# A selective-scan stage: B and C of two batches convolved together, two copies moved to ScalarE, the opening rearranged, and the masked B·C product left in PSUM

## The chip, the cores and the metric

The kernel runs on the 8 cores of one Trainium2 chip, as one launch. All cores run the same program. The metric is the device time of the slowest core in microseconds, and its median over the runs.

## The reference

The program is a stack of ten small layers on a tensor of 8 batches x 512 tokens x 128 features. The change touches one of them, a selective scan. What it computes, for each batch (L = 512, 8 heads of 32, state 16):

```python
zxbcdt = u @ W_in.T                       # z0, x0, (unused), xBC = x|B|C, dt
dt  = softplus(zxbcdt[..., -8:] + dt_bias);  A = -exp(A_log)
xBC = silu(causal_conv(xBC, conv_w, 4 taps) + conv_b)
x, Bm, Cm = xBC[..., :256], xBC[..., 256:272], xBC[..., 272:288]
h_t = exp(dt_t * A) * h_(t-1) + dt_t * x_t * B_t ;  y_t = h_t . C_t + D * x_t
y = layernorm(y);  y = sigmoid(y @ W_gate.T + b_gate) * y
out = concat([silu(z0) * x0, y]) @ W_out.T
```

## The kernel before

Every core computes the first recurrent layer and this scan for all 8 batches; later layers run on the core's own batch. `mamba_scan` is one block in which each engine has its own program, written out by hand; semaphores are the only order between engines, and within an engine the order is that of the code.

The **opening** (`rates` on ACT, POOL and DVE, `RATES` on PE) serves all batches at once. DVE and POOL normalise 32 tiles of 128 tokens (L1807), PE turns them in 8 groups of four (L1837), ACT copies each group to `XT` (L1986). PE projects batch 0 (`project`, L1890; one item of `ITEMS` is 48 or 128 features by 512 tokens, and one fp32 product is two PE instructions) and the raw rates (L1827). Then comes a chain over all tokens: softplus on DVE with an Exp and a Ln on ACT (L2177 to L2190, L1998, L2000), running sums on PE (L1856, L1858), their exponentials on ACT (L2004, L2005), a split of the sums in three bf16 parts on DVE (L2201 to L2206), 32 transposes of them on PE (L1866, four parts of eight), and four copies to `cumT` (ACT L2012, DVE L2211).

The **scan** goes over the batches b = 0..7 in chunks c = 0..3 of 128 tokens, numbered ci = 4b + c. For each chunk PE turns x and B and multiplies B by C (`chunk_front`, L1908 to L1910, into bank 2 + ci % 2), forms differences of the running sums (`chunk_differences`, L1918, L1921), turns the finished output of the chunk before (`chunk_turn`, L1949), reads the old state and adds to it (`chunk_back`, L1934, L1935), and mixes inside the chunk (L1942). ACT copies the turned chunk to `xt` (L2061) and takes the Exp of the differences into `Eb` (L2068). POOL weighs `xt` (L2111, L2112) and fades the state (L2118). DVE masks B times C by a triangle (`triangle`, L2236), multiplies it into `Eb` (`mix`, L2246), advances the state (`advance`: L2260 and L2262, for c = 0 a copy, L2264), adds the skip (`skip`, L2272) and finishes the output (`finish`: L2282, for c = 0 a copy, L2284). L1942 of a chunk waits for `mixed` and for `y_used`, the finish of the chunk before.

While batch b is scanned, batch n = b + 1 is prepared: PE projects bc (B and C) and xs0 after chunk 0, xs1 after chunk 1, z0 and z1 after chunk 3, x0 and x1 after the front of the next batch; ACT takes the first tap of the convolution (L2026, L2031) and later the Silu (L2036 to L2052), DVE (`other_tap`, L2224) and POOL (L2124) add the other taps. For bc that is one ACT and three DVE instructions of 48 partitions per batch.

Of the kernel before, what the change touches and what calls it, by code (L numbers as in the profile page):

```python
# [13 lines left out]
P = 128  # L14
# [1707 lines left out]
def mamba_scan(env):  # L1722
# [4 lines left out]
    with ExitStack() as ctx:  # L1727
# [3 lines left out]
        bct = sb("bct", [P, 2, P])  # L1731
# [6 lines left out]
        sel32 = spare[:, 2 * MH * P:3 * MH * P]  # L1738
# [24 lines left out]
        triangled = sem("triangled")  # L1763
# [26 lines left out]
        ITEMS = [("bc", 0, 48), ("xs", 0, P), ("xs", 1, P), ("z0", 0, P), ("z0", 1, P), ("x0", 0, P), ("x0", 1, P)]  # L1790
# [8 lines left out]
        EARLY_ROWS = {3: 2, 4: 3, 6: 4}  # L1799

# [13 lines left out]
        @block.sync  # L1814
        def _(sp):

            sp.wait_ge(x_turned, 6)
            sp.dma_start(sel32[:, :], env["s_in"]).then_inc(slanded, 16)

        @block.tensor  # L1820
        def _(pe):
            def turned_rows():
# [6 lines left out]

                for g in range(G):  # L1830
# [22 lines left out]
            def cumulative_sums():  # L1853

                pe.wait_ge(steps, 8)
# [4 lines left out]
            def turn_sums():  # L1860

                pe.wait_ge(steps, 14)
                pe.wait_ge(cs_cleared, 1)
                for q in range(4):
                    for c in range(8):
                        mm = pe.transpose(banks[2 + q].bitcast(BF16)[0:96, c * P:(c + 1) * P], cs[:, q * 8 + c, :], idb[:, :])  # L1866
                    mm.then_inc(cum_turned, 1)

            def sums_copied():
                pe.wait_ge(prep, 2)  # L1870
                pe.wait_ge(cum_copied, 1)
                pe.wait_ge(cum_cleared, 1)

            RATES = [turned_rows, cumulative_sums, turn_sums, sums_copied]

            def project(b, v, k):
# [3 lines left out]
                if b == 0:  # L1880
                    if k in (4, 5):
                        pe.wait_ge(p1_dve, k - 3)
                    elif k == 6:
                        pe.wait_ge(p1_act, 5)
                elif k < 4:
# [3 lines left out]
                a = WL[name][0] + m * P  # L1889
                pe.matmul(bank_of(b, k)[0:rows, :], env["W"][:, a:a + rows], XT[:, bass.ds(b * N, N)],  # L1890
                          start=True, stop=True).then_inc(p1_full, 1)

            def chunk_front(b, u, c):
# [7 lines left out]
                if ci == 0:  # L1901

                    pe.wait_ge(rest_copied, 3)
# [48 lines left out]
            def one(b, u, scan, proj):  # L1952
# [15 lines left out]
                if proj:  # L1968
                    chunk_front(b + 1, v, 0)
# [8 lines left out]
        def _(act):  # L1978
            act.sem_inc(decay, 1)

            def rates():
# [14 lines left out]
                wide_input(0, 1)  # L1996
                act.wait_ge(steps, 3)
                act.activation(ry, rt, ACT.Exp).then_inc(act_done, 1)  # L1998
                act.wait_ge(steps, 4)
                act.activation(rln, ru, ACT.Ln).then_inc(act_done, 1)  # L2000

            def decays():
                act.wait_ge(cum_sums, 2)
                act.activation(flat(ecum[:, :, :]), banks[1][:, 0:NT * MH], ACT.Exp).then_inc(act_done, 1)  # L2004
                act.activation(flat(etot[:, :, :]), banks[4][:, 0:NT * MH], ACT.Exp).then_inc(act_done, 1)  # L2005
                act.wait_ge(steps, 10)
# [9 lines left out]
            def first_tap(b, v, k):  # L2016

                rows = ITEMS[k][2]
                act.wait_ge(p1_full, b * 7 + k + 1)
                i = (k - 1) % 3  # L2020
# [12 lines left out]

            def small_inputs(n):
                act.wait_ge(taps, n * 6 + 3)
                act.activation(BT[:, n % 2, :], acc[0:16, 2, :], ACT.Silu).then_inc(conv_ready, 1)  # L2036
                act.activation(CT[:, n % 2, :], acc[32:48, 2, :], ACT.Silu).then_inc(conv_ready, 1)
# [60 lines left out]
        def _(pool):  # L2098
# [27 lines left out]
            def rates():  # L2126

                pool.wait_ge(small, 5)
# [25 lines left out]
        def _(dve):  # L2154
# [11 lines left out]
            def rates():  # L2166
# [12 lines left out]
                step(dve.tensor_scalar(ra, rx, -1.0, None, ALU.mult))  # L2179
                step(dve.tensor_tensor(rt, rx, ra, ALU.min))  # L2180
                dve.wait_ge(act_done, 2)
                step(dve.tensor_scalar(ru, ry, 1.0, None, ALU.add))
                step(dve.tensor_scalar(ra, ru, -1.0, None, ALU.add))
                step(dve.tensor_tensor(ra, ry, ra, ALU.subtract))
                dve.wait_ge(act_done, 3)
                dve.tensor_tensor(ra, ra, rln, ALU.add).then_inc(logged, 1)
                dve.wait_ge(logged, 1)
                step(dve.scalar_tensor_tensor(dt[:, :, :], rx, 0.0, ra, ALU.max, ALU.add))
                dve.wait_ge(act_done, 1)
                step(dve.scalar_tensor_tensor(ra, dt[:, :, :], -1.0, ea[:, :].unsqueeze(1).to_broadcast(sh), ALU.mult, ALU.mult))  # L2190

            def select_rows():
                dve.wait_ge(slanded, 16)
                dve.tensor_copy(sel[:, :], sel32[:, :]).then_inc(prep, 1)
                dve.tensor_scalar(nsel[:, :], sel32[:, :], -1.0, None, ALU.mult).then_inc(prep, 1)

            def sums():

                select_rows()
                dve.wait_ge(act_done, 5)  # L2200
                step(dve.tensor_copy(flat(rcum), banks[1][:, 0:NT * MH]))  # L2201
                step(dve.tensor_tensor(flat(rt), banks[4][:, 0:NT * MH], flat(rcum), ALU.subtract))
                step(dve.tensor_copy(cs[:, :, 0:MH], rcum))
                step(dve.tensor_tensor(rcum, rcum, cs[:, :, 0:MH], ALU.subtract))
                step(dve.tensor_copy(cs[:, :, 32:32 + MH], rcum))
                step(dve.tensor_tensor(cs[:, :, 64:64 + MH], rcum, cs[:, :, 32:32 + MH], ALU.subtract))  # L2206
# [8 lines left out]
            def other_tap(b, v, k, j):  # L2215

                rows = ITEMS[k][2]
# [359 lines left out]
```

## Time and profile before

| | |
|---|---|
| median of the runs | 808.56 us |
| the profiled execution | 809.34 us |
| its slowest core, first to last instruction | 807.6 us (core 2; the others 801.3 to 806.7) |
| scan stage on core 2 (from L232 of this stage to that of the next) | 96.0 to 314.0 us |
| granted clock of PE, mean of the span | 0.873 |

Times in the rows below are microseconds from the span's start on core 2. PE is the matmul engine, PEld its weight loads, DVE the vector engine, ACT the scalar engine, POOL the general one; L-numbers are lines of the kernel before. The clock of PE is given as a share of 2.4 GHz, and 0.50 is its other level, 1.2 GHz.

### The profile page before, as it was taken

What the parts mean: (1) busy time and instruction counts of PE and PEld (TensorE: products, weight loads), DVE (VectorE), ACT (ScalarE), POOL (GpSimd) and SP (SyncE); (2) the same over time, 40 slices, a digit from 0 to 9 for tenths busy, and PEclk for the clock granted to TensorE, in tenths of its full rate; (3) what the DMA queues carried; (4) which work ended last, traced back from release to release, by engine and by line L of the source; (5) the groups of instructions that cost most, each with busy time, mean ns of one, the idle gap of its engine ahead of it and who ended that gap; (6) DMA issues with size and microseconds to landing.
All of it is one profiled execution on the core that took longest, in us unless ns stands there. A gap on an engine that the chain in (4) does not pass through costs nothing. (4 is left out here: it accounts for less than half of the span.)

```text
span 807.6 us, 10749 instructions; the slowest of 8 cores (801.3 to 807.6 us)
## 1 busy us (share of the span) xinstructions
PE 630.4 (78%) x3551; PEld 376.2 (47%) x3585; DVE 536.7 (66%) x1478; ACT 355.0 (44%) x590; POOL 222.3 (28%) x289
## 2 busy tenths in 40 slices
PE   0899696999999996999797877998495525578975
PEld 0786364444444443777686453222253302343433
DVE  4566857788887887452686668881676767557623
ACT  1354473667666663433354332366222243132451
POOL 0300152554544562534752151000011303200000
PEclk9999887999999996999899796699697656577998
DMA  9200000000000000000300001100000000002000
GB/s 254 75 1 1 0 27 1 2 1 1 1 2 1 1 1 2 1 1 1 104 1 0 2 1 38 32 1 1 1 0 1 0 0 0 0 9 62 2 1 14
DMA packets 5727, 13.06 MB, mean 16 GB/s; under 512 B 1352, under 2 KB 4264, under 8 KB 5288
## 3 DMA queue, kind: packets, MB, share of 16 engines
q1 hardware_dynamic: 5240, 9.38, 3.8%
q10 hardware_dynamic: 432, 2.99, 1.4%
q8 instruction: 29, 0.48, 0.2%
q14 instruction: 26, 0.21, 0.1%
HBM read 9.25 MB, written 0.26 MB: 12 GB/s over the span
## 5 line engine op out<-in xcount | busy, mean ns | idle before, releaser
L1623 DVE TENSOR_REDUCE a_mx<-PS 128x1 f32<-128x512 f32 (+3 forms) x128 | 67.8, 583 | 21.0 <-PE PS L1453 12.7
L1563 ACT ACTIVATE a_Pb<-PS 128x1024 f32<-128x1024 f32 (+3 forms) x64 | 52.8, 866 | 58.7 <-PE PS L1488 29.9
L1890 PE MATMUL PS<-XT,W 128*128 128x512 f32 (+1 forms) x112 | 63.8, 682 | 0.0
L458 ACT ACTIVATE r_gates<-PS,W 128x256 f32<-128x256 f32 x96 | 40.9, 473 | 47.1 <-PE PS L415 45.0
L409 PE MATMUL PS<-XT,W 128*128 128x256 f32 x192 | 49.6, 397 | 1.7 <-DMA own_slot<-own 1.7
L415 PE MATMUL PS<-r_c,W 128*128 128x256 f32 x192 | 48.0, 387 | 0.0
L1451 PE MATMUL PS<-Ks,Qs 128*128 128x512 bf16 (+3 forms) x120 | 42.8, 401 | 6.2 <-DVE a_mx L1623 3.7
L2246 DVE SCALAR_TENSOR_TENSOR XN<-XN,ms_bct 128x1024 f32<-128x1024 f32 x32 | 41.2, 1289 | 3.6
L409 PEld LDWEIGHTS PS<-XT,W 128*128 128x128 f32 x192 | 37.9, 199 | 7.7 <-DMA own_slot<-own 2.1
L2068 ACT ACTIVATE XN<-PS 128x1024 f32<-128x1024 f32 x32 | 32.9, 1029 | 17.8 <-PE PS L1921 17.7
L415 PEld LDWEIGHTS PS<-r_c,W 128*128 128x128 f32 x192 | 36.8, 197 | 4.9
L319 DVE SCALAR_TENSOR_TENSOR X<-PS,X 128x512 f32<-128x512 f32 x16 | 11.0, 689 | 41.9 <-PE PS L304 38.4
L2111 POOL TENSOR_TENSOR ms_xw<-ms_xt,mb_ws 128x256 f32<-128x256 f32 x32 | 21.3, 665 | 62.7 <-ACT ms_xt L2061 62.7
L1486 PE MATMUL PS<-Qs,Ks 128*128 128x512 bf16 (+3 forms) x123 | 34.0, 352 | 5.4 <-DMA Qs<-a_mT 3.5
L526 DVE TENSOR_TENSOR r_tmp<-r_gates,r_c 128x256 f32<-128x256 f32 x32 | 17.6, 551 | 29.3 <-ACT r_gates L458 28.8
L2224 DVE SCALAR_TENSOR_TENSOR ms_acc<-PS,W,ms_acc 48x511 f32<-48x511 f32 (+5 forms) x48 | 35.6, 741 | 1.4 <-ACT ms_acc L2026 0.4
L289 PE MATMUL PS<-W,own_XN 128*128 128x128 f32 x28 | 9.4, 467 | 32.0 <-DVE own_XN L261 27.3
L396 PE MATMUL PS<-W,XN 128*128 128x128 f32 x64 | 11.1, 311 | 26.7 <-DVE XN L367 26.7
L1451 PEld LDWEIGHTS PS<-Ks,Qs 128*128 128x128 bf16 x128 | 12.5, 103 | 41.4 <-DVE a_mx L1623 31.6
L2426 POOL TENSOR_TENSOR mo_gy<-mo_gt,mo_nT 128x512 f32<-128x512 f32 x16 | 20.3, 1270 | 38.8 <-ACT mo_gt L2408 38.8
L2461 PE MATMUL PS<-mo_nT,W 128*128 128x512 f32 x64 | 30.7, 626 | 0.1
L1502 PE MATMUL PS<-a_Pb,Va 128*32 128x512 f32 (+3 forms) x256 | 29.0, 525 | 0.4 <-ACT a_Pb L1563 0.4
(405 smaller groups left out, 1552.6 us busy)
## 6 DMA issues: line engine op xcount, KB each, us to landing
W<-w ACTq DMA_DIRECT2D x1, 1900.0 KB, 17.7
W<-w SPq DMA_DIRECT2D x1, 1900.0 KB, 21.5
WE<-e SPq DMA_DIRECT2D x1, 1536.0 KB, 9.5
X<-x SPq DMA_DIRECT2D x2, 512.0 KB, 8.7
X<-x ACTq DMA_DIRECT2D x2, 512.0 KB, 9.0
Qs<-a_qparts SPq DMA_DIRECT2D x12, 80.0 KB
Ks<-a_kparts SPq DMA_DIRECT2D x12, 80.0 KB
r_w_raw<-q SPq DMA_DIRECT2D x1, 560.0 KB, 7.8
```

What stands on the lines that cost most here:

```text
L409: pe.matmul(banks[3 * h_ + k][:, 0:HALF], w(wx), rows, start=True, stop=False)
L415: pe.matmul(banks[3 * h_ + k][:, 0:HALF], w(u), c[:, h_, :], start=False, stop=True).then_inc(sums_ready, 1)
L458: act.activation(gates[:, h_, k, :], banks[3 * h_ + k][:, 0:HALF], fn, bias=w(b)).then_inc(gate_ready, 1)
L1451: mm = pe.matmul(bank[:, 0:cols], Qs[:, h, qt * P:(qt + 1) * P], Ks[:, h, 0:cols], start=True, stop=not causal)
L1486: mm = pe.matmul(bank[:, q0:N], Ks[:, h, kt * P:(kt + 1) * P], Qs[:, h, q0:N], start=True, stop=not causal)
L1563: act.activation(Pb[:, kt % 2, 2 * pair:2 * pair + 2, q0:N], PS[:, 2 * pair:2 * pair + 2, q0:N], ACT.Exp).then_inc(exped, 1)
L1623: take(kind, n, lambda bank: dve.tensor_reduce(mx[:, g % 2, qt * JH + j:qt * JH + j + 1], bank[:, 0:cols], AX_X, ALU.max))
L1890: pe.matmul(bank_of(b, k)[0:rows, :], env["W"][:, a:a + rows], XT[:, bass.ds(b * N, N)], start=True, stop=True).then_inc(p1_full, 1)
L2068: act.activation(Eb[:, ci % 2, :, :].rearrange("p (q h) t -> p q (h t)", q=2), PS[:, 0:2, :], ACT.Exp).then_inc(decay, 1)
L2224: dve.scalar_tensor_tensor(acc[0:rows, i, j:N], bank[0:rows, 0:N - j], w("convw", rows)[:, i * DCONV + 3 - j:i * DCONV + 4 - j], acc[0:row ...
L2246: dve.scalar_tensor_tensor(Eb[:, p, :, :], Eb[:, p, :, :], 1.0, bct[:, p, :].unsqueeze(1).to_broadcast([P, MH, P]), ALU.min, ALU.mult).the ...
L2461: mm = pe.matmul(banks[2 + m], env["W"][:, a:a + P], nT[:, u, k, :], start=(k == 0), stop=(k == 1))
```

## The change

- **B and C of two batches.** `bc` now gives 64 rows. In even batches PE makes two products into one bank, that batch's in partitions 0 to 63 and the next batch's in 64 to 127; ACT's first tap and DVE's three other taps then run once over 128 partitions, with the tap weights doubled in a new tile `cwbc`, which POOL fills with four small copies at the start. In odd batches project, first tap and other taps of bc only move semaphores.
- **First copies.** The two copies of DVE for c = 0 (`H`, L2264, and `Y`, L2284) become ACT instructions, `first_state` behind the Exp of chunk 1 and `first_y` ahead of the Exp of chunk 2.
- **Triangle.** `bct` is gone: DVE masks B times C in place in its PSUM bank, and `mix` reads it there.
- **Opening.** PE runs 12 products of the identity ahead of the first transposes; batch 0's projections wait for two copied groups, not one. DVE's softplus chain is shorter by two instructions. The selection matrices (`sel`, `nsel`) load into another part of XN, two groups earlier, and are made ahead of the softplus chain. The split of the sums waits for the first product alone, and PE turns two parts, then forms the differences of chunk 0, then turns the other two; the wait for the DVE copies moves from the front of chunk 0 to that of chunk 1.

```diff
-        bct = sb("bct", [P, 2, P])
+        cwbc = sb("cwbc", [P, DCONV + 1])
-        sel32 = spare[:, 2 * MH * P:3 * MH * P]
+        sel32 = spare[:, MH * P:2 * MH * P]
-        ITEMS = [("bc", 0, 48), ...
+        ITEMS = [("bc", 0, 64), ...
-            sp.wait_ge(x_turned, 6)
+            sp.wait_ge(x_turned, 4)
@@ PE @@
+        AWAITING_NORM = 12
+                for _ in range(AWAITING_NORM):
+                    pe.matmul(banks[5][:, 0:P], w("ident"), w("ident"), start=True, stop=True)
-                        pe.wait_ge(x_copied, 1)
+                        pe.wait_ge(x_copied, 2)
-                pe.wait_ge(steps, 14)
+                pe.wait_ge(steps, 12)
                 pe.wait_ge(cs_cleared, 1)
-                for q in range(4): ...
+                turn_part(0)
+                turn_part(1)
+            def turn_rest():
+                pe.wait_ge(steps, 13)
+                turn_part(2)
+                turn_part(3)
+                if k == 0 and b % 2:
+                    pe.sem_inc(p1_full, 1)
+                    return
+                if k == 0:
+                    pe.matmul(bank_of(b, k)[64:64 + rows, :], env["W"][:, a:a + rows], XT[:, bass.ds((b + 1) * N, N)], ...)
                 pe.matmul(bank_of(b, k)[0:rows, :], env["W"][:, a:a + rows], XT[:, bass.ds(b * N, N)], ...)
-                if ci == 0:
+                if ci == 1:
                     pe.wait_ge(rest_copied, 3)
                 if proj:
+                    if not scan:
+                        turn_rest()
                     chunk_front(b + 1, v, 0)
@@ ACT @@
+            def first_state(b):
+                act.wait_ge(s_sums, b * 4 + 1)
+                act.activation(H[:, :], banks[5][0:16, 0:DI], ACT.Copy).then_inc(state, 1)
+            def first_y(b):
+                act.wait_ge(y_sums, b * 4 + 1)
+                act.activation(Y[:, b * 4, :], banks[4][:, DI:2 * DI], ACT.Copy).then_inc(y_used, 1)
                     if scan and c < TPG - 1:
                         chunk_inputs(ci)
+                    if scan and c == 1:
+                        first_y(b)
                     if scan and c < TPG - 1 or proj and c == TPG - 1:
                         chunk_decay(ci)
+                    if scan and c == 0:
+                        first_state(b)
@@ DVE @@
+                dve.wait_ge(slanded, 16)
+                dve.tensor_copy(sel[:, :], sel32[:, :]).then_inc(prep, 1)
+                dve.tensor_scalar(nsel[:, :], sel32[:, :], -1.0, None, ALU.mult).then_inc(prep, 1)
                 dve.wait_ge(raw, 1)
-                dve.wait_ge(act_done, 5)
+                dve.wait_ge(cum_sums, 1)
+                if k == 0 and b % 2:
+                    dve.sem_inc(taps, 1)
+                    ...
+                    return
-                dve.tensor_tensor(bct[:, p, :], banks[2 + p][:, DI + 16:DI + 16 + P], w("tri"), ALU.mult).then_inc(triangled, 1)
+                bc = banks[2 + p][:, DI + 16:DI + 16 + P]
+                dve.tensor_tensor(bc, bc, w("tri"), ALU.mult).then_inc(triangled, 1)
-                dve.scalar_tensor_tensor(Eb[:, p, :, :], Eb[:, p, :, :], 1.0, bct[:, p, :].unsqueeze(1)...
+                dve.scalar_tensor_tensor(Eb[:, p, :, :], Eb[:, p, :, :], 1.0, banks[2 + p][:, DI + 16:DI + 16 + P].unsqueeze(1)...
```

## Rows read from the trace of the kernel before

**Rows 1.** Windows: busy us by engine in a stretch; then PEclk, DMA share, GB/s.
```profile
105.00:117.00 12.00, 11.73 (x89) 9.97 (x88) 5.45 (x7) 10.87 (x18) 6.27 (x4) 1.00 0.14 44
123.00:131.00 8.00, 4.76 (x32) 3.86 (x33) 4.53 (x11) 2.10 (x4) 0.00 (x0) 0.50 0.00 1
152.00:155.00 3.00, 3.00 (x20) 1.25 (x13) 2.39 (x10) 2.58 (x5) 1.08 (x1) 0.58 0.00 0
181.00:203.00 22.00, 20.35 (x158) 10.50 (x159) 19.14 (x44) 15.38 (x22) 11.34 (x15) 1.00 0.00 1
```
**Rows 2.** Timeline: start, length, engine, line; in brackets idle before and releaser. One batch.
```profile
161.12 0.65 PE L1942 MATMUL PS<-XN,ms_xdt 128*32 128x128 f32 x16
161.70 2.12 PE L1890 MATMUL PS<-XT,W 128*48 128x512 f32 x4
166.27 0.60 PE L1935 MATMUL PS<-ms_xw,ms_xt 128*16 128x256 f32 x2
175.98 0.64 PE L1942 MATMUL PS<-XN,ms_xdt 128*32 128x128 f32 x16 [1.15 <-DVE mb_Y L2282]
...
161.12 0.41 DVE L2264 COPY ms_H<-PS 16x256 f32<-16x256 f32 x1
161.84 0.61 DVE L2272 SCALAR_TENSOR_TENSOR ms_yT<-ms_xc,W,PS 128x128 f32<-128x128 f32 x2 [0.31 <-PE PS L1942]
163.90 2.29 DVE L2224 SCALAR_TENSOR_TENSOR ms_acc<-PS,W,ms_acc 48x511 f32<-48x511 f32 x3
166.33 0.42 DVE L2284 COPY mb_Y<-PS 128x256 f32<-128x256 f32 x1
166.91 0.42 DVE L2260 TENSOR_TENSOR ms_t<-PS,mb_ecum 128x256 f32<-128x256 f32 x1 [0.16 <-PE PS L1935]
...
183.63 0.41 DVE L2264 COPY ms_H<-PS 16x256 f32<-16x256 f32 x1
...
168.54 0.78 ACT L2026 ACTIVATE ms_acc<-PS,W 128x512 f32<-128x512 f32 x1 [1.93 <-PE PS L1890]
```
**Rows 3.** Timeline of the opening, first part.
```profile
96.01 0.18 DVE L232 TENSOR_SCALAR ms_ve<-MV 128x32 f32<-128x32 f32 x1 [0.60 <-PEq L341]
98.63 1.96 PE L1837 MATMUL PS<-W,XN 128*128 128x128 f32 x8 [6.17 <-DVE XN L1807]
100.52 3.95 PE L1890 MATMUL PS<-XT,W 128*48 128x512 f32 x4
105.10 0.60 ACT L1986 ACTIVATE XT<-PS 128x512 f32<-128x512 f32 x1 [3.88 <-PE PS L1837]
119.08 0.42 ACT L1998 ACTIVATE mb_Y<-mb_Y 128x256 f32<-128x256 f32 x1
```
**Rows 4.** Timeline of the opening, second part.
```profile
122.73 1.22 PE L1856 MATMUL PS<-mb_Y,W 128*128 128x256 f32 x2 [2.78 <-DVE mb_Y L2190]
125.53 0.42 DVE L2201 COPY mb_Y<-PS 128x256 f32<-128x256 f32 x1 [1.53 <-ACT mb_etot L2005]
128.04 3.65 PE L1866 MATMUL PS<-mb_idb,mb_Y 128*96 128x128 bf16 x32 [3.24 <-DVE mb_Y L2206]
131.72 0.69 DVE L2211 COPY mb_cumT<-PS 96x1024 bf16<-96x1024 bf16 x1 [0.17 <-PE PS L1866]
136.49 0.39 PE L1935 MATMUL PS<-ms_xw,ms_xt 128*16 128x256 f32 x1 [1.18 <-POOL ms_xdt L2112]
```
**Rows 5.** DMA issues: queue, KB each, median us from issue to landing.
```profile
XN<-s SPq DMA_DIRECT2D x1, 512.0 KB, 3.4
```
**Rows 6.** Two lines of the kernel: duration ns min/median/max, first and last start.
```profile
L2246 DVE SCALAR_TENSOR_TENSOR XN<-XN,ms_bct x32: 1224/1226/1461, 134.6 to 307.6; 128x1024 f32<-128x1024 f32 x32
L2112 POOL TENSOR_TENSOR ms_xdt<-ms_xt,mb_dt x32: 608/615/1596, 134.8 to 305.6; 128x256 f32<-128x256 f32 x32
```
**Rows 7.** Timeline of PE: projections of z0 and z1 in two batches.
```profile
152.35 3.68 PE L1890 MATMUL PS<-XT,W 128*128 128x512 f32 x4
176.56 1.98 PE L1890 MATMUL PS<-XT,W 128*128 128x512 f32 x4
```

More of the change, by code:

```diff
@@ L1860, in turn_sums, with turn_part @@
             def turn_sums():
-                pe.wait_ge(steps, 14)
+                pe.wait_ge(steps, 12)
                 pe.wait_ge(cs_cleared, 1)
[L1864 to L1867, printed above, removed]
+                turn_part(0)
+                turn_part(1)
+            def turn_part(q):
+                for c in range(8):
+                    mm = pe.transpose(banks[2 + q].bitcast(BF16)[0:96, c * P:(c + 1) * P], cs[:, q * 8 + c, :], idb[:, :])
+                mm.then_inc(cum_turned, 1)
             def sums_copied():
@@ L1996, in rates @@
                 wide_input(0, 1)
+                act.wait_ge(steps, 2)
+                act.activation(ry, rt, ACT.Exp).then_inc(act_done, 1)
                 act.wait_ge(steps, 3)
-                act.activation(ry, rt, ACT.Exp).then_inc(act_done, 1)
-                act.wait_ge(steps, 4)
                 act.activation(rln, ru, ACT.Ln).then_inc(act_done, 1)
@@ L2003, in decays @@
                 act.wait_ge(cum_sums, 2)
+                act.activation(flat(etot[:, :, :]), banks[4][:, 0:NT * MH], ACT.Exp).then_inc(act_done, 1)
+                act.wait_ge(steps, 8)
                 act.activation(flat(ecum[:, :, :]), banks[1][:, 0:NT * MH], ACT.Exp).then_inc(act_done, 1)
-                act.activation(flat(etot[:, :, :]), banks[4][:, 0:NT * MH], ACT.Exp).then_inc(act_done, 1)
-                act.wait_ge(steps, 10)
+                act.wait_ge(steps, 13)
                 act.activation(ry, rt, ACT.Exp).then_inc(act_done, 1)
@@ L2016, in first_tap @@
             def first_tap(b, v, k):
-                rows = ITEMS[k][2]
                 act.wait_ge(p1_full, b * 7 + k + 1)
+                if k == 0:
+                    if b % 2:
+                        act.sem_inc(p1_act, 1)
+                    else:
+                        if b:
+                            act.wait_ge(conv_ready, b * 4)
+                        act.wait_ge(cw_copied, 4)
+                        act.activation(acc[:, 2, :], bank_of(b, 0), ACT.Identity, bias=cwbc[:, DCONV:DCONV + 1],
+                                       scale=cwbc[:, 3:4]).then_inc(p1_act, 1)
+                    return
+                rows = P
                 i = (k - 1) % 3
@@ L2185, in rates @@
+                step(dve.scalar_tensor_tensor(ra, rx, 0.0, ra, ALU.max, ALU.subtract))
                 dve.wait_ge(act_done, 3)
[L2186 to L2189, printed above, removed]
+                step(dve.tensor_tensor(dt[:, :, :], ra, rln, ALU.add))
                 step(dve.scalar_tensor_tensor(ra, dt[:, :, :], -1.0, ea[:, :].unsqueeze(1).to_broadcast(sh), ALU.mult, ALU.mult))
[L2192 to L2195, printed above, removed]
@@ L2215, in other_tap @@
             def other_tap(b, v, k, j):
-                rows = ITEMS[k][2]
+                rows = P
                 i = (k - 1) % 3
@@ L2278, in finish @@
                 own = banks[4][:, DI:2 * DI]
-                dve.wait_ge(y_sums, ci + 1)
                 if c:
+                    dve.wait_ge(y_sums, ci + 1)
                     dve.wait_ge(carried, b * 3 + c)
                     dve.tensor_tensor(row(Y, ci), own, t1[:, :], ALU.add).then_inc(y_used, 1)
-                else:
-                    dve.tensor_copy(row(Y, ci), own).then_inc(y_used, 1)
             def measure(first, n):
```

52 lines of the change are left out of this document (32 added, 20 removed).

## The prediction

> **What bounds the kernel now.** I read the windows first, to see which engine is full in which stretch [rows 1]. In the opening from 105 to 117 us PE is busy for 11.73 of 12 us and ACT for 10.87. From 123 to 131 no engine is full and PE is at a granted clock of 0.50, its lower level: a chain of short steps. In a steady stretch of the scan, 181 to 203, PE has 20.35 of 22 us and DVE 19.14, so a busy share alone cannot say which of the two sets the pace. The timeline of one batch can [rows 2]. A batch takes 183.63 - 161.12 = 22.5 us. PE runs without a gap from the mixing of chunk 0 (161.12) through bc and xs0 (161.70, 2.12 us) to the state sums of chunk 1 (166.27 to 166.87). In that part DVE waits for PE twice: its skip waits 0.31 us, although a copy to H stands ahead of it, and L2260 waits 0.16 us, although a copy to Y stands ahead of it. So **up to chunk 1, PE sets the pace**. After that DVE has no gap until the finish of chunk 2, for which PE waits 1.15 us (175.98): there DVE sets it. Third, ACT: it is idle for 1.93 us before the first tap of xs1 (168.54).
>
> **B and C of two batches, odd n.** DVE loses three taps (2.29 us with their gaps [rows 2]) and ACT one. While n = 1, 3, 5, 7 is prepared, PE loses the bc product, which is half of the 2.12 us for bc and xs0 [rows 2]: 1.06 us, on the path that sets the pace. All that follows must be ready earlier too. DVE mixes chunk 1 by about 164.0 (it has no taps behind that now) and would next be needed at 165.8. On ACT the xs0 tap moves up by as much as PE does. So I take -1.06 in full, four times: **-4.2 us**. If something on ACT held it back, 0.
>
> **Even n.** The second product writes partitions 64 to 127 of the same bank. Does it run beside the first? L1942 is the nearest row: 16 instructions of 128 columns on 32-wide output strips take 0.65 us [rows 2], where the two instructions of a full-width product take 1.06 us for 512 columns each, 0.13 per 128; 16 of those one behind another would need 2.1 us. Strips next to each other overlap there, so I take 0. The other end is +1.06 each for n = 2, 4, 6 and for batch 0 in the opening, +4.2 us.
>
> **The copies for H and Y.** They cost DVE 0.41 and 0.42 us a batch [rows 2], and buy nothing: ahead of both DVE would only wait longer for PE. On ACT they are hidden in the 1.93 us. Queued behind `first_y`, which waits for PE's turn of chunk 0, are the Exp of chunk 2 and the xs1 tap; the Exp ends some 0.65 us later (the wait for the turn, then a copy of 0.4), and mix of chunk 2 comes over 1 us after that. H, behind the Exp of chunk 1, is ready near 163.1 instead of 161.5; POOL's fade and PE's state product of chunk 1, just ahead of 166.27, have time for it. Without that cover each copy would cost 0.4 us a batch. I take 0.
>
> **Triangle in PSUM.** A DVE instruction that writes PSUM is not in the trace; one that reads it is. From L2260 (256 columns, PSUM, 0.42) to `mix` (1024 columns, SBUF alone, 1.226 [rows 6]) a straight line gives 0.69 for 511 columns; the PSUM taps have 0.76 each, with gaps [rows 2]. So a PSUM operand costs between 0 and 0.07 us; I take 0 for mask and mix. The upper end, on the four instructions of chunks 2 and 3, where DVE sets the pace, is 0.28 a batch, 2 us in all. The Trainium skill, "VectorE: DVE Perf Modes", the section on the TRN2 errata, speaks against this edit: it gives a PSUM source 120 fixed cycles where an SBUF source has 58. By that the sum would be about 2 us higher, which is the same as the upper end.
>
> The gain is contention. `mix` is 1.226 us in the median and 1.461 at most, and POOL's L2112 is 0.615 and 1.596 at most, when the two overlap [rows 6]. The Trainium skill, "SBUF — State Buffer", "Who interferes with whom", says that a DVE instruction with two SBUF inputs shuts out a GpSimd one that reads SBUF; with one of them in PSUM it would not, and the long ones here agree. POOL is not waited for in the scan. The mix of chunk 3 is, so the 1.15 us stall loses up to 1.461 - 1.226 = 0.23 us. But ACT is the next to be late: its chain of Exp, table load and four Silu ends just as PE reaches the front of the next batch. I take -0.1 a batch, **-0.7 us** in seven (0 to -1.6).
>
> **Opening, first part.** PE enters the block about when DVE does, 96.0 [rows 3]. 24 instructions of the identity at 0.245 us each (3.95 us for 4 x 512 columns at the lower level [rows 3]) would end at 101.9. After its idle times here the engine worked at half clock from 98.63 until after 104 and from 128.04 to about 132; if the identity products, begun at 96.0, are granted the full clock at 100 at the earliest, they end between 100.9 and 101.9. I take 101.2: 2.6 us later than the transposes start now. After it the clock is full: both groups turned and copied by ACT need 1.9 us, bc and xs0 2.12 instead of 3.95, the third group 0.65, so ACT's third copy starts at 101.2 + 4.65 = 105.85 instead of 105.10 [rows 3], and ACT is nearly full from there on: **+0.75 us** (+0.45 to +1.5). POOL's four copies are hidden behind the identity products: at the 0.6 us of a short POOL instruction [rows 6] they delay its first tile by some 0.8 us, and the tiles of two groups are ready before 101. The step that softplus saves ahead of the Exp at 119.08 [rows 3] brings nothing, as that Exp waits for ACT's own table load.
>
> **Opening, second part.** Behind the Ln one DVE step of 0.42 us and its gap go, so the first sums start at 122.73 - 0.46 = 122.27 and end 1.22 later [rows 4]. DVE now goes on from there, 123.55, instead of 125.53; its six steps take 2.51 us now (to 128.04), one of them, 0.46 with its gap, moves behind the others, so they end at 125.6 and turning starts there: -2.4. The first eight turns (a quarter of 3.65 us) and ACT's copy of about 1 us are through near 127.75. Then the differences of chunk 0 go, 2048 columns, and sixteen more turns, 2048 columns again: 1.8 us each at half clock (4096 columns took 3.65 [rows 4]), 0.9 at full. DVE's last copy, now 131.72 [rows 4], starts at 131.5 or 131.0; the two gate products and the first mix, all DVE, follow it as now. But today PE then waits for POOL's L2112, stretched by that mix, until 136.49 [rows 4]; this stretch falls away. L1942 of chunk 0 starts at 135.35 or 134.9 instead of 136.6, and the skip behind it, which no longer has H ahead of it, gains up to 0.3 more: **-1.6 us** (-1.3 to -1.9). `sel` is asked for two groups earlier, near 107, and lands 3.4 us later [rows 5], while DVE idles until 117: no cost; were it late, DVE's softplus would wait.
>
> **Sum.** -4.2 + 0 + 0 - 0.7 + 0.75 - 1.6 = -5.8 us. The profiled execution has 809.34 us, 0.78 above the median of the runs: 803.5 by its own time, **802.8 us** by the median.
>
> **Rivals.**
> - *The two bc products run one after the other.* For: each is 64 wide, twice the strip of L1942. Four times 1.06: -5.8 + 4.2, 807.0 us.
> - *ACT holds back the odd batches.* `first_state` and `first_y` stand in its queue ahead of the xs0 tap and of an Exp, and then the 1.06 of PE is idle time. Against: the 1.93 us. Sum -1.6: 807.0 us.
> - *DVE sets the pace everywhere.* For: 19.14 of 22 us busy [rows 1]. Then each odd n gives 2.29 + 0.83 + gaps = 3.2 us and each even one 0.93: 12.8 + 2.8, with 1.6 for the mix and 0.85 net from the opening about -18: 790.6 us. Against: its two waits for PE, which the copies do not fill.
> - *Slower: the clock falls more often.* Behind the 1.15 us stall the clock stood at 0.58 in one batch [rows 1], and z0 and z1 then took 3.68 us instead of 1.98 [rows 7]: 1.70 us. On core 2 this happened in two of seven batches. Less PE work could let it fall in all: five times 1.70 = 8.5, 811.3 us. From the fourth additional fall the kernel is slower than before. Against: the stall itself gets shorter, and if both falls go, -3.4.
>
> **How the numbers follow.** 60% for my forecast; with no fall left and the lower ends its range reaches to about 798.0, with the upper ends to about 804.6. Products in turn 16%, ACT 6%: both at 807.0. More falls 11%, DVE 7%. The range 798.0 to 807.5 holds the first three, 82%. Only the DVE case lies more than 2% (about what a measurement of this kernel can tell from no change) below 808.56: faster 7%. None is over 2% above it; I leave 2% for what I do not see. Within 2%: 91%.
>
> **What would show it.** On the changed kernel's timeline, batches should alternate near 21.4 and 22.4 us from L1942 of chunk 0 to the next; where the second product is in turn, the longer ones have 23.5. bc and xs0 of an even n should stay near 2.1 us. DVE should wait longer ahead of the skip of chunk 0 and of L2260. POOL's L2112 should stay near 0.61 us, the mix near 1.23. ACT's third copy should start near 105.9 (if the identity products end by 99, my first part is wrong), L1942 of chunk 0 near 135. Falls show as z products near 3.7 us. I am wrong if the waits of PE for DVE shrink by whole microseconds a batch, or if ACT is idle nowhere ahead of the xs1 tap.

## The result and the profile after

The changed kernel takes **802.7 us** (median; 800.9 to 804.0) against 808.5 for the kernel before on the same chip, a ratio of 0.9923 with an interval of 0.9911 to 0.9936. By the bound of 2% that is no change, as forecast; the interval shows a gain of 0.6 to 0.9%. The forecast was 802.8 us, in a range of 798.0 to 807.5. In some executions some of the cores ran longer at a lower clock, and times here leave these out (with them the kernel before has 808.8); in the first run of two experiments below nearly all were such, in their later stages (838 us for the kernel before), so only the scan stage is read there, and both were run once more.

The profiled execution took 802.46 us; its slowest core is core 1, whose scan stage begins at 95.98, as that of core 2 did before (96.01), so times can be laid side by side. I split a core's span in three: the **opening** (from L232 of the stage to the first skip), the **scan** (from there to L232 of the next stage), and the rest of the kernel.

| slowest core | opening | scan | of it clock falls | rest | span |
|---|---|---|---|---|---|
| before, core 2 | 41.6 | 176.4 | 3.4 (two) | 589.6 | 807.6 |
| after, core 1 | 41.1 | 169.5 | 1.5 (one) | 590.1 | 800.7 |

A clock fall here is a stretch of the scan in which PE's granted clock is at 0.50 while it projects z0 and z1; it is counted by what that projection (a z product) takes above 1.98 us [rows 7]. The gain lies in the scan: 4.9 us of work and 1.9 us of falls. The rest of the kernel is outside the change; in one run it was 585.5 to 590.1 us on the eight cores, and which core is last changes from run to run.

The scan, on the timeline of PE (start, length; in brackets the idle time before, and its releaser):

```profile
157.68 0.64 PE L1962 MATMUL PS<-XN,ms_xdt 128*32 128x128 f32 x16
158.26 0.64 PE L1908 MATMUL PS<-XT,W 128*64 128x512 f32 x1
158.26 0.64 PE L1910 MATMUL PS<-XT,W 128*64 128x512 f32 x1
158.74 0.59 PE L1908 MATMUL PS<-XT,W 128*64 128x512 f32 x1
158.74 1.65 PE L1910 MATMUL PS<-XT,W 128*64 128x512 f32 x3
172.33 0.64 PE L1962 MATMUL PS<-XN,ms_xdt 128*32 128x128 f32 x16 [1.05 <-DVE mb_Y L2333]
172.91 1.98 PE L1910 MATMUL PS<-XT,W 128*128 128x512 f32 x4
180.03 0.64 PE L1962 MATMUL PS<-XN,ms_xdt 128*32 128x128 f32 x16
180.61 1.13 PE L1910 MATMUL PS<-XT,W 128*128 128x512 f32 x2
...
281.76 0.65 PE L1962 MATMUL PS<-XN,ms_xdt 128*32 128x128 f32 x16 [1.06 <-DVE mb_Y L2333]
282.34 3.44 PE L1910 MATMUL PS<-XT,W 128*128 128x512 f32 x4
```

The second bc product (L1908) and the first (L1910) run side by side: both start at 158.26, and bc and xs0 end at 160.39, 2.13 us after they began, as with one bc product [rows 2]. While n = 3 is prepared, only xs0 is left (180.61, 1.13 us). The stall ahead of chunk 3 is 1.05 us instead of 1.15. One z product met a fall (3.44).

DVE's t1 of chunk 1 (the first instruction of `advance`, once L2260, now L2313) marks the batches:

```profile
141.15 0.42 DVE L2313 TENSOR_TENSOR ms_t<-PS,mb_ecum 128x256 f32<-128x256 f32 x1 [1.96 <-PE PS L1955]
...
163.50 0.42 DVE L2313 TENSOR_TENSOR ms_t<-PS,mb_ecum 128x256 f32<-128x256 f32 x1 [0.70 <-PE PS L1955]
...
184.84 0.42 DVE L2313 TENSOR_TENSOR ms_t<-PS,mb_ecum 128x256 f32<-128x256 f32 x1 [1.91 <-PE PS L1955]
```

The first two periods are 22.35 and 21.34 us, the longer one with an even n in preparation, and DVE waits 1.96 or 0.70 us for PE where it waited 0.16 [rows 2]. The later odd n, 5 and 7, take 21.70 and 21.69. In each of the two DVE stands idle for 0.57 us instead of 0.21 at the end of the batch, once ahead of its second gate product (L2349) and once ahead of the finish of chunk 3 (L2333), on all eight cores alike, and PE then waits 0.36 us for that finish. For n = 5:

```profile
222.69 0.69 DVE L2349 TENSOR_TENSOR mb_mlp<-XN,PS 128x512 f32<-128x512 f32 x1 [0.57 <-DVE mb_mlp L2349]
224.07 0.64 PE L1962 MATMUL PS<-XN,ms_xdt 128*32 128x128 f32 x16 [0.36 <-DVE mb_Y L2333]
```

What holds DVE there the trace does not show. The kernel before has one such idle time, also at n = 5, with a period of 22.87 us where its others have 22.5.

Two views by source line, `mix` on DVE and the weighing of `xt` on POOL (ns, min/median/max, as [rows 6]):

```profile
L2299 DVE SCALAR_TENSOR_TENSOR XN<-XN,PS x32: 1220/1222/1223, 135.0 to 300.4; 128x1024 f32<-128x1024 f32 x32
```
```profile
L2158 POOL TENSOR_TENSOR ms_xdt<-ms_xt,mb_dt x32: 604/615/622, 134.2 to 297.5; 128x256 f32<-128x256 f32 x32
```

The long ones of both (1461 and 1596 before) are gone.

The opening, first part and second part, on the timeline of all engines (as [rows 3, 4]):

```profile
95.70 5.46 PE L1832 MATMUL PS<-W 128*128 128x128 f32 x24 [3.27 <-PEq L341]
100.96 1.46 PE L1840 MATMUL PS<-W,XN 128*128 128x128 f32 x8
105.77 0.60 ACT L2008 ACTIVATE XT<-PS 128x512 f32<-128x512 f32 x1 [2.66 <-PE PS L1840]
...
122.95 1.22 PE L1859 MATMUL PS<-mb_Y,W 128*128 128x256 f32 x2 [2.21 <-DVE mb_Y L2240]
124.27 0.42 DVE L2245 COPY mb_Y<-PS 128x256 f32<-128x256 f32 x1 [1.38 <-PE PS L1859]
126.33 1.94 PE L1872 MATMUL PS<-mb_idb,mb_Y 128*96 128x128 bf16 x16 [1.31 <-DVE mb_Y L2249]
130.23 1.91 PE L1872 MATMUL PS<-mb_idb,mb_Y 128*96 128x128 bf16 x16
131.32 0.69 DVE L2256 COPY mb_cumT<-PS 96x1024 bf16<-96x1024 bf16 x1 [2.33 <-PE PS L1872]
132.18 0.69 DVE L2256 COPY mb_cumT<-PS 96x1024 bf16<-96x1024 bf16 x1 [0.17 <-PE PS L1872]
134.98 1.22 DVE L2299 SCALAR_TENSOR_TENSOR XN<-XN,PS 128x1024 f32<-128x1024 f32 x1
136.34 0.64 PE L1962 MATMUL PS<-XN,ms_xdt 128*32 128x128 f32 x16 [0.88 <-DVE XN L2299]
137.05 0.61 DVE L2323 SCALAR_TENSOR_TENSOR ms_yT<-ms_xc,W,PS 128x128 f32<-128x128 f32 x2 [0.85 <-PE PS L1962]
```

The third copy starts 9.79 us after the stage began (9.09 before), the first sums come 0.25 us later than before, the first skip 0.54 us earlier. On core 0 of the same run the clock rose earlier: its third copy starts 8.21 us after the stage began, its first skip 39.1 us. PE's clock in the second part, by windows (columns as in [rows 1]):

```profile
124.00:128.00 4.00, 2.69 (x19) 1.97 (x17) 2.71 (x7) 1.63 (x4) 0.00 (x0) 0.50 0.00 0
128.00:132.00 4.00, 3.70 (x30) 2.96 (x29) 1.36 (x2) 1.49 (x2) 0.00 (x0) 0.50 0.03 6
```

### The profile page after: what moved, and what is told of

The parts are those of the page before. It is cut to its first block and busy times, and to the rows that moved or that the text cites. A ratio compares the mean times of both kernels' runs of the same rounds, so it can differ in the third digit from the quotient of the medians.

```text
span 800.7 us, 10846 instructions; the slowest of 8 cores (795.7 to 800.7 us)
## 1 busy us (share of the span) xinstructions
PE 635.7 (79%) x3609; PEld 381.6 (48%) x3609; DVE 519.0 (65%) x1448; ACT 355.7 (44%) x602; POOL 206.8 (26%) x293
## 5 line engine op out<-in xcount | busy, mean ns | idle before, releaser
L1910 PE MATMUL PS<-XT,W 128*128 128x512 f32 (+1 forms) x104 | 56.3, 650 | 0.0
L1451 PE MATMUL PS<-Ks,Qs 128*128 128x512 bf16 (+3 forms) x128 | 47.6, 421 | 5.2 <-DVE a_mx L1623 3.1
L2299 DVE SCALAR_TENSOR_TENSOR XN<-XN,PS 128x1024 f32<-128x1024 f32 x32 | 39.1, 1222 | 3.7
L1486 PE MATMUL PS<-Qs,Ks 128*128 128x512 bf16 (+3 forms) x128 | 36.2, 361 | 5.7 <-DMA Qs<-a_mT 4.9
L1962 PE MATMUL PS<-XN,ms_xdt 128*32 128x128 f32 x512 | 23.8, 279 | 10.0 <-DVE mb_Y L2333 8.4
```

The lines of the kernel that those rows point to most:

```text
L1451: mm = pe.matmul(bank[:, 0:cols], Qs[:, h, qt * P:(qt + 1) * P], Ks[:, h, 0:cols], start=True, stop=not causal)
L1486: mm = pe.matmul(bank[:, q0:N], Ks[:, h, kt * P:(kt + 1) * P], Qs[:, h, q0:N], start=True, stop=not causal)
L2299: dve.scalar_tensor_tensor(Eb[:, p, :, :], Eb[:, p, :, :], 1.0, banks[2 + p][:, DI + 16:DI + 16 + P].unsqueeze(1).to_broadcast([P, MH, P]) ...
```

## The experiments

My theory: the scan's gain is bc's PE time, the triangle gives a little, the copies nothing; and the falls follow PE's stall ahead of chunk 3. Rivals: DVE sets the pace; ACT or the products in turn hold back the bc edit; the clock, not the edits, makes the difference. In the table, time and ratio are of all undisturbed executions, the other columns of the eight cores of the profiled one (of the two kernels that were run twice, the second run). `bc_alone` is the kernel before with the bc edit alone. The others are the changed kernel with one edit: bc for each batch again (`bc_each`), the masked product back in SBUF (`tri_sbuf`), the first copies back on DVE (`first_dve`), 6 or no identity products in the opening (`norm6`, `norm0`), PE's stall ahead of chunk 3 filled (`fill`), DVE's gate products earlier (`gates`), PE's waits in the second part of the opening filled (`warm`). "Scan" leaves out what a z product took above 1.98 us; "falls" counts z products over 2.6 us per core.

| kernel | time, us | ratio to before | opening | scan | falls |
|---|---|---|---|---|---|
| before | 808.5 | 1 | 41.1 to 41.7 | 173.0 to 173.6 | 2 on five cores, 1 on two, 0 on one |
| after | 802.7 | 0.9923 (0.9911 to 0.9936) | 39.1 to 41.1 | 167.8 to 168.1 | 1 on all |
| bc_alone | 807.6 | 0.9981 (0.9965 to 0.9997) | 41.9 to 42.5; one 51.7 | 168.4 to 168.5 | 0 on all |
| bc_each | 805.7 | 0.9944 (0.9924 to 0.9965) | 37.9 to 41.0 | 171.4 to 172.4 | 1 on five, 3, 5, 0 on others |
| tri_sbuf | 803.5 | 0.9918 (0.9895 to 0.9941) | 37.9 to 41.3 | 168.4 to 169.0 | 0 to 4 |
| first_dve | 799.4 | 0.9864 (0.9831 to 0.9896) | 37.9 to 41.0 | 168.0 to 168.6 | 0 on five, 1 on three |
| norm6 | 804.3 | 0.9934 (0.9911 to 0.9957) | 38.3 to 41.1 | 167.9 to 168.1 | 1 on six, 0 on two |
| norm0 | 805.8 | 0.9964 (0.9950 to 0.9978) | 40.9 to 41.2; three 45.3 | 167.8 to 168.1 | 1 on five, 0 on three |
| fill | 801.0 | 0.9886 (0.9863 to 0.9909) | 40.1 to 41.1 | 167.9 to 168.4 | 0 on all |
| gates | 801.4 | 0.9887 (0.9863 to 0.9910) | 36.8 to 40.0 | 168.0 to 168.4 | 0 on five, 1 to 2 on three |
| warm | 799.4 | 0.9871 (0.9851 to 0.9892) | 37.4 to 38.7 | 167.8 to 168.3 | 1 on all |
| fill, gates, warm | 798.1 | 0.9868 (0.9853 to 0.9883) | 37.1 to 37.8 | 167.9 to 168.5 | 0 on all |

### B and C: one part alone, and that part undone

The kernel before, with only the bc products and taps of two batches together:

```diff
-                        pe.wait_ge(x_copied, 1)
+                        pe.wait_ge(x_copied, 2)
...
+                if k == 0 and b % 2:
+                    pe.sem_inc(p1_full, 1)
+                    return
...
+                if k == 0:
+                    pe.matmul(bank_of(b, k)[64:64 + rows, :], ..., XT[:, bass.ds((b + 1) * N, N)], ...)
...
```

> The kernel before, with the products, first taps and other taps of B and C of two batches together and nothing else. The prediction's term: -4.2 us (4 x 1.06 in odd n, even n 0), 804.6 against 808.8. By what undoing it cost (3.2 us), 805.6. Rival 'products in turn': no change, 808.8. Rival 'DVE sets the pace everywhere': more than -9, under 800. One more or one fewer fall of the clock shifts any of these by 1.7 us on the core that has it.

The scan went from 173.1 to 168.4 us, by 4.7 (medians of the eight cores), and all falls were gone: stages of 210.4 to 211.0 us on seven cores. DVE's t1 of chunk 1 shows the two periods, 22.53 and 21.54:

```profile
141.31 0.42 DVE L2293 TENSOR_TENSOR ms_t<-PS,mb_ecum 128x256 f32<-128x256 f32 x1 [0.73 <-PE PS L1944]
...
163.84 0.42 DVE L2293 TENSOR_TENSOR ms_t<-PS,mb_ecum 128x256 f32<-128x256 f32 x1 [0.16 <-PE PS L1944]
...
185.38 0.42 DVE L2293 TENSOR_TENSOR ms_t<-PS,mb_ecum 128x256 f32<-128x256 f32 x1 [0.74 <-PE PS L1944]
```

Still the time came out at 807.6, which no theory had, for one core of eight was 8 us behind the others (spans of two cores):

```profile
core 0: 796.8 us, clock 0.874
...
core 6: 805.6 us, clock 0.869
```

Windows of that core, then of core 0, in the same stretch of the opening:

```profile
104.00:110.00 6.00, 6.00 (x26) 5.27 (x25) 4.06 (x6) 2.53 (x4) 2.50 (x1) 0.50 0.00 0
110.00:116.00 6.00, 6.00 (x22) 4.45 (x21) 0.82 (x2) 3.23 (x6) 1.26 (x1) 0.50 0.00 0
```
```profile
104.00:110.00 6.00, 6.00 (x43) 4.89 (x42) 4.44 (x6) 4.28 (x8) 2.88 (x1) 0.98 0.00 0
```

PE has no gap in this stretch on either core, but on core 6 it stays at 1.2 GHz until 130.2 (26 instructions where core 0 has 43); on core 0 the clock was up from 104.2, 9.3 us after its stage began. In each of the eight runs at least one core ended at 805.5 us or later, while most ended at 795 to 801. So the bc edit alone shows 1.4 us of its 4.7 in the time (807.6 against 809.0 for the kernel before on that chip); in the profiled execution the rest is lost on the core with the late clock. On the other seven the opening is 41.9 to 42.5 us instead of 41.1 to 41.7: the edit makes batch 0's products wait for two copied groups too.

The other way round, the changed kernel with bc for each batch again:

```diff
-        ITEMS = [("bc", 0, 64), ...
+        ITEMS = [("bc", 0, 48), ...
...
-                if k == 0 and b % 2:
-                    pe.sem_inc(p1_full, 1)
-                    return
...
```

> The changed kernel, but B and C are projected and tapped for each batch again (48 partitions); all the rest stays. Theory (PE sets the pace up to chunk 1, and the missing product of 1.06 us is what the odd batches gain): the batches are all near 22.4 us from L1962 of chunk 0 to the next, none near 21.3, and the kernel takes 4 x 1.06 = 4.2 us more, about 807.0. Rival (DVE sets the pace, its three taps of 2.3 us are the gain): 4 x 2.3 = 9 us more, about 812. Rival (only the opening and the copies matter): no more than 1 us, about 803.

3.0 us slower than the changed kernel, but falls differ too (one core has five, 6.9 us); the scan without them is 171.5 instead of 168.0. So bc is worth 3.5 us here and 4.7 alone, around the 4.2 of the forecast. Of the 1.2 us between the two, 0.7 are DVE's idle times of the changed kernel shown above, which take 0.36 us each: `bc_alone` has none where the kernel before has one, and `bc_each` has one (a period of 22.70) where the changed kernel has two. The other 0.5 us is not settled. Where no such idle time falls, an odd n takes 21.34 us in the changed kernel and 22.33 in `bc_each`, 21.54 in `bc_alone` and 22.52 in the kernel before: 1.0 us less each time, where 1.06 was taken. The two rivals of the bc edit, products in turn and ACT holding back, would have left almost nothing of it, and DVE as the bound would have made it 9 us or more; all three are out.

### The triangle back in SBUF

```diff
-                dve.tensor_tensor(bc, bc, w("tri"), ALU.mult)...
+                dve.tensor_tensor(bct[:, p, :], bc, w("tri"), ALU.mult)...
...
```

> The changed kernel, but the masked product of B and C goes to a tile in SBUF again and mix reads it there. Theory (an SBUF tile lets mix and POOL shut each other out, and only the mix of chunk 3 is on the path): mix up to 1.46 us again, POOL's second weighing and fade up to 1.6, PE's wait ahead of chunk 3 back from 1.06 to about 1.15, the kernel 0 to 1.6 us slower, 802.7 to 804.3. Rival (a PSUM operand costs the vector engine 0.07 us an instruction, so that the edit loses): mix shorter where POOL is idle, the kernel up to 2 us faster. Rival (the shorter wait is also what keeps PE's clock up): falls in 1.5 batches a core again instead of 1, 1 to 2 us slower on top.

The time does not tell it from the changed kernel (803.5), the scan does: 168.4 to 169.0, 0.5 us longer. The view of `mix` shows why:

```profile
L2300 DVE SCALAR_TENSOR_TENSOR XN<-XN,ms_bct x32: 1224/1266/1640, 134.6 to 300.9; 128x1024 f32<-128x1024 f32 x32
```

The contention with POOL is back (on the same core its weighing takes up to 1598 ns again, 622 in the changed kernel). The masking itself costs 284 ns in the median into SBUF and 292 into PSUM.

### The copies back on DVE

```diff
+                if not c:
+                    dve.tensor_copy(H[:, :], banks[5][0:16, 0:DI]).then_inc(state, 1)
...
+                if not c:
+                    dve.tensor_copy(row(Y, ci), own).then_inc(y_used, 1)
```

> The changed kernel, with the copies for H and Y of chunk 0 back on DVE. My theory: PE sets the pace up to chunk 1, and DVE only waits longer for it (in the changed kernel 1.9 and 0.7 us ahead of t1 of chunk 1, L2313, in turn), so the two copies of 0.42 us fit in: 802.7 us as the changed kernel, within 1; t1 of chunk 1 should follow a shorter wait, and the periods stay near 22.35 and 21.35. Rival (DVE sets the pace): +0.8 us in each of 7 batches, 808. In between: only batches of odd n, with 0.7 us of wait, lose 0.1 to 0.3 each, some 803.5.

The scan is nearly the same, 168.0 to 168.6. The copy to Y and t1 of chunk 1 on DVE, first with n = 1 in preparation, then with n = 2:

```profile
138.72 0.42 DVE L2329 COPY mb_Y<-PS 128x256 f32<-128x256 f32 x1 [0.79 <-PE PS L1969]
139.88 0.42 DVE L2310 TENSOR_TENSOR ms_t<-PS,mb_ecum 128x256 f32<-128x256 f32 x1 [0.74 <-PE PS L1955]
...
161.68 0.42 DVE L2329 COPY mb_Y<-PS 128x256 f32<-128x256 f32 x1
162.23 0.42 DVE L2310 TENSOR_TENSOR ms_t<-PS,mb_ecum 128x256 f32<-128x256 f32 x1
```

The copies fill the wait: 1.96 us become 0.79 and 0.74, 0.70 become none (the wait of 0.70 belongs to the even n, not to the odd ones as I had written). DVE as the bound everywhere is out. But they are not quite free: for n = 5 and 7 the period is 21.51 us, and the changed kernel has 21.34 where DVE does not stand idle, so a pair of copies on DVE costs some 0.2 us in an odd n. In the scan as a whole this hardly shows, as a late start of DVE like the two above comes once here (0.37 us, ahead of a mask, in a period of 21.88 us for n = 3) and twice with the copies on ACT. The time is even 3 us lower than with the copies on ACT, though the longest stage is about the same (210.8 and 210.6 us): five cores have no fall, and the rest of the kernel took 585.1 to 587.3 us instead of 585.5 to 590.1. That part I did not trace to a cause.

### PE's stall filled

Four products of the identity into a free bank, ahead of the wait in chunk 3:

```diff
+                if c == TPG - 1 and b < G - 1:
+                    for _ in range(4):
+                        pe.matmul(banks[2][:, 0:P], w("ident"), w("ident"), start=True, stop=True)
                 pe.wait_ge(y_used, ci + 2)
```

> The changed kernel, with 4 products of the identity (8 PE instructions, about 0.9 us) into a free bank ahead of PE's wait of 1.06 us for the output of chunk 2, in the seven batches that have another behind them. Nothing is added to a path if they fit into the wait. Theory (that wait is what the fall of PE's clock follows, at 1.7 us each): no projections of z0 and z1 near 3.5 us on any core, the slowest core 1.4 to 1.7 us faster, about 801.2. Rival (the falls come from elsewhere, as from the batch's mean activity): one fall on nearly every core as before, 802.7. If the products don't fit, 7 x 0.1 us slower.

No fall on any core, and 801.0 us. The fillers take the place of the stall (1.16 us, where it had 1.05), and L1965 (the mixing) no longer waits:

```profile
169.26 1.16 PE L1960 MATMUL PS<-W 128*128 128x128 f32 x8
170.38 0.65 PE L1965 MATMUL PS<-XN,ms_xdt 128*32 128x128 f32 x16
170.96 1.98 PE L1910 MATMUL PS<-XT,W 128*128 128x512 f32 x4
```

The fillers remove the idle time and add work at once, so which of the two keeps the clock up is not told apart.

### The identity products of the opening

Twelve become six, then none:

```diff
-        AWAITING_NORM = 12
+        AWAITING_NORM = 6
```

> The changed kernel with 6 products of the identity ahead of the first transposes, not 12. At 0.455 us each (12 took 5.46) they end near 98.4, just ahead of the first normalised group at 98.6. Theory (the second half of the 12 only holds the transposes back): first transposes at 98.6, full clock still from about 101.7, the projections of batch 0 end near 103.5, ACT's third copy starts near 104.1 instead of 105.8, the kernel 1.6 us faster, about 801.1. Rival (12 are needed for the clock to rise in time): the clock stays at half until about 104.6, the projections take 3.95 us, the third copy starts near 105.7 and nothing is gained, 802.7.

> The changed kernel without its 12 identity products. From the run with B and C of two batches alone, which has no identity products either: on seven cores PE's clock rose 8 us after the start, and on one core PE stayed at 0.50 for 30 us and reached its first skip 51.7 us after the start instead of 42.1; its slowest core was nearly always such a one (805.6 us against 796 to 798). My theory: the identity products buy no time on the other cores (first skip 40.8 to 41.1 as in the changed kernel), they keep a core from this long opening; without them one or more cores of a run have a first skip 9 us later, and the time is 804 to 807 instead of 802.7. Rival (the prediction's way of counting, +0.75 us for the identity products): without them 802.0, and no core is far behind.

> The changed kernel without its 12 identity products, once more, for its time: in the run before, later stages of both kernels were disturbed on that chip. There, three of eight cores had their first skip 45.3 to 46.2 us after the start, and five 40.2 to 41.0. My theory, with that size: one or more cores of a run are 4 to 5 us late, and the slowest sets the time, 804 to 807. Rival: 802 and no core behind.

With six, five cores reached their first skip 40.8 to 41.1 us after the start, as with twelve, and three, whose clock was up again in the second part, after 38.3 to 38.4: no gain for the slowest. With none, in both runs five cores were not faster either (40.3 to 41.2), and three were 4 to 5 us late. The time was 805.8 us. One late core and one other, windows of the first part:

```profile
104.00:110.00 6.00, 6.00 (x24) 4.86 (x24) 4.63 (x7) 2.17 (x4) 1.35 (x1) 0.50 0.31 87
110.00:116.00 6.00, 6.00 (x28) 4.86 (x27) 1.15 (x2) 4.37 (x7) 2.35 (x2) 0.56 0.00 0
```
```profile
104.00:110.00 6.00, 6.00 (x46) 4.95 (x45) 4.51 (x7) 4.75 (x8) 2.51 (x1) 1.00 0.29 87
```

On the other core the third copy starts 104.31 - 94.51 = 9.80 us after the start, with the products 9.79. So they cost nothing there, and no core of any profiled execution with 12 or 6 of them had the late opening. The expected rival (802, no core behind) is out. That the late cores also make the 805.8 us is not shown: in the profiled execution, with 802.6 us the shortest of its run, they end at 797.0 to 799.5, and the slowest core is another (800.8).

### The second part: DVE's order, and PE's waits

The gate products ahead of the second DVE copy of `cumT`:

```diff
+                    if q == 2:
+                        gated(0)
                     dve.wait_ge(cum_turned, q + 1)
...
-                    if not scan:
-                        gated(n)
```

> The changed kernel, with DVE's two gate products (L2349, 132.78 to 134.36, between DVE's copies of cumT and the first triangle) moved ahead of the second DVE copy of cumT, into a wait of 2.33 us that DVE has there. My theory: the late part of the opening's second part is DVE's chain of gates, triangle and mix, so the first mix goes from 134.98 to about 133.5, and L1962 of chunk 0 is then held by POOL's xdt and the state sums, until 135.46 instead of 136.34: -0.9 us, 801.8. Rival: the chain that matters runs over PE's turns and POOL, and the time stays at 802.7.

The first skip comes after 39.9 or 40.0 us on four cores, 1.0 us earlier than the 41.0 of most cores in the changed kernel, and earlier still on the other four; the time is 801.4 us. L1962 of chunk 0 now follows the state sums without a wait (PE's timeline), which is the bound that was expected:

```profile
133.95 0.60 PE L1955 MATMUL PS<-ms_xw,ms_xt 128*16 128x256 f32 x2
134.44 0.64 PE L1962 MATMUL PS<-XN,ms_xdt 128*32 128x128 f32 x16
```

Four and two identity products in PE's waits there:

```diff
+                for _ in range(4):
+                    pe.matmul(banks[2][:, 0:P], w("ident"), w("ident"), start=True, stop=True)
                 pe.wait_ge(steps, 7)
...
+                for _ in range(2):
+                    pe.matmul(banks[2][:, 0:P], w("ident"), w("ident"), start=True, stop=True)
                 pe.wait_ge(steps, 12)
```

> The changed kernel, with identity products of PE in its waits of the opening's second part: four ahead of the wait for the softplus (PE is idle there from 120.73 to 122.95), two ahead of the wait for the split (125.02 to 126.33), at 0.48 us each at half clock. My theory: what the second part lacks against the prediction is mostly the granted clock, 0.50 from 120 to 132, and it is PE's waits that let it fall; with them filled, the second half of the turns takes 1.06 us instead of 1.91 and the differences 0.9 instead of 1.86, as on three cores of the run with 6 identity products, whose first skip came 2.6 us earlier: 41.1 to about 38.5 from the start to the first skip, 800.1 us. Rival: the clock stays at 0.50, or DVE's chain (gates, mix) takes all of it: 802.7. Second rival: the fillers run past the waits, and the sums start later: up to 803.3.

All eight cores reached the first skip after 37.4 to 38.7 us, and the time is 799.4 us. Windows of PE's clock on core 0, where 0.50 stood before:

```profile
124.00:128.00 4.00, 1.95 (x25) 1.49 (x25) 2.73 (x7) 1.68 (x4) 0.00 (x0) 1.00 0.02 6
128.00:132.00 4.00, 3.77 (x42) 2.79 (x40) 2.80 (x5) 1.82 (x3) 1.54 (x3) 1.00 0.00 0
```

### The three together

> The changed kernel with the three edits together that each gained: identity products ahead of PE's wait in chunk 3 (no clock falls in the scan), the gate products moved ahead (first skip 1.0 us earlier), identity products in the opening's second part (clock up, first skip 2.5 us earlier; it left one fall per core in the scan, which the first edit should take). If they add up: first skip 37.0 to 37.6 us after the start, scan behind it 168.2, stage 205.5 instead of 210.5, and 797.7 us against 802.7. If the gates and the clock gain the same time: first skip 38.4, stage 206.5, 798.7. If the filled waits bring a new fall elsewhere, 1.7 more.

> The three edits together, once more, for their time: in the run before, the scan stage was 205.2 to 206.2 us on all eight cores (210.5 in the changed kernel), but later stages of both kernels were disturbed. If what lies around the stage stays as it is: 802.7 - 4.8 = 797.9 us; up to 2 us more or less by the later stages.

The stage was 205.2 to 206.1 us on all cores in both runs, and the time 798.1 us: 10.4 less than the kernel before on that chip (808.5), 4.6 less than the changed kernel. It beats both. Gates and clock add up nearly, 37.1 to 37.8 us to the first skip.

## Why the prediction was right, and which steps were not

- **bc, odd n: -4.2 us.** Held: -4.7 alone, 3.5 when undone. The batches alternate at 22.35 and 21.34 as written (22.4 and 21.4) at first; for n = 5 and 7 DVE's idle time at the end of the batch makes it 21.70, which no step had. PE does set the pace up to chunk 1.
- **bc, even n: 0.** Held: the two products start together, 2.13 us for bc and xs0.
- **Copies on ACT: 0.** Held for the scan as a whole (167.8 to 168.1 us with them, 168.0 to 168.6 with the copies on DVE). The reason, that DVE would only wait longer for PE, held in full for the even n; in an odd one the copies on DVE cost some 0.2 us. The 3 us by which the time is lower with them on DVE lie in the falls and outside the stage, and their cause is open.
- **Triangle: operand 0, contention -0.7.** Held: -0.5 by undoing it; the stall shrank by 0.1 us a batch (1.15 to 1.05), as taken. `mix` with an operand in PSUM takes 1222 ns; it took 1226 with SBUF alone. The rule of the Trainium skill, "VectorE: DVE Perf Modes", on the TRN2 errata, by which the PSUM source has the larger fixed cost, is not borne out by this instruction. That of "SBUF — State Buffer", "Who interferes with whom", is: 1223 ns at most, 1640 with two operands in SBUF.
- **Opening, first part: +0.75.** The size held (+0.70 at the third copy, 9.79 against 9.09; the identity products end at 101.16, forecast 101.2). The reason did not. I put it down to the identity products, which end after the transposes could have begun. Without them the third copy is just as late (9.80): what costs then is that the products of batch 0 wait for two copied groups, so that they begin 5.42 us after the start instead of 4.51, and run at the lower clock for 3.90 us. And what the identity products are good for, a clock that is up on every core, stood in no step: I took the clock of one core's trace for that of all.
- **Opening, second part: -1.6.** This term was mis-sized: -0.54 - 0.70 = -1.24. With the first part's 0.70 added, its steps came as written up to DVE's last copy of `cumT` (132.2, measured 132.18), at the colder of my two ends: the differences and the second half of the turns stayed at 0.50. Then gates, triangle and mix took 136.34 - 132.18 = 4.16 us to L1962, where I had 135.35 - 131.5 = 3.85. Both are seen in the experiments: moving the gates gave 1.0 us, the clock 2.4.
- **Clock falls: 0.** This step failed. I counted the falls as unchanged, with more of them as the rival on the slower side; there were fewer, one per core instead of two on most, 1.9 us on the slowest core. With the stall filled no core had one, in `fill` and in both runs of the three edits, so the stall is part of what brings a fall. It is not all of it: `bc_alone` kept its stall of 1.15 us and had none, and in the changed kernel all seven stalls are 1.05 us long and one draws a fall. Which one, and why, stays open.

By the profiled executions the sum came out 1.0 us too high (803.5 against 802.46): 0.3 us too much gain in the opening, 1.9 us of falls not counted, 0.5 us more in the rest of the slowest core. The medians agree to 0.1 us only because the profiled execution lay 0.8 us above the median before the change and 0.3 below it after: that is luck.

## What to carry to other kernels

Read PE's granted clock on every core before pricing an opening: the slowest core sets the time, and a late clock delayed single cores of the eight by 4 to 10 us. A wait of PE that can't be removed can be filled with products into a free bank; they cost nothing here where they ended with the wait or before, and they paid in the stall and in the second part of the opening. Ahead of the first transposes they kept all cores from the late opening, though what that is worth in the median is not shown. Where busy shares leave two engines open as the bound, look for the one that waits for the other at the same place in each period: work put on the one that waits is nearly free up to the length of its wait (0.2 us of 0.83 here), and work taken from it buys as little.

## What the runs showed of the hardware that was not expected

- In two windows PE was busy for 6.00 of 6.00 us at a granted clock of 0.50 (core 6 of `bc_alone`), while core 0 had 0.98 in the first of them with the same program. Which core ends late changes from run to run (core 6, 5, or 0 with another).
- Two fp32 products of 64 columns of weights each, into partitions 0 to 63 and 64 to 127 of one bank, run side by side by the trace (both 158.26, 0.64 us), and cost nothing over one (2.13 us for bc and xs0, 2.12 before).
- Two instructions of DVE and POOL were longer while they overlapped, in the opening of the changed kernel, where `nsel` is now made beside POOL's taps: `nsel` took 1.76 us, and 0.69 in the kernel before, where it is made without POOL beside it; the first two of POOL's taps took 2.92, and 2.49 before. Nothing waited for `nsel`. Timeline of DVE and POOL:

```profile
112.00 0.69 DVE L2228 CAST ms_sel<-XN 128x1024 bf16<-128x1024 f32 x1
112.39 2.92 POOL L2170 TENSOR_TENSOR ms_acc<-ms_acc,XN 128x511 f32<-128x511 f32 x2 [4.41 <-ACT ms_shifted L2064]
112.60 1.76 DVE L2229 TENSOR_SCALAR ms_nsel<-XN 128x1024 bf16<-128x1024 f32 x1
```
